# Reordering the shift, the scale chain, the transposes and a weights unit around the half chunks of a quantized matmul

### What does this kernel compute?

```python
def fake_quant(x, scale, zp):
    q = jnp.clip(jnp.round(x / scale + zp), 0.0, 255.0)
    return (q - zp) * scale

# x: (2, 1024, 2048) f32, ctx: (2, 2048, 2048) f32
x = x + jnp.matmul(fake_quant(layernorm(x), s1, z1), fake_quant(ctx, s2, z2))
w = dequantize_3bit(weight_q3, weight_norm).reshape(2048, 2048)
x = x + (jnp.einsum('bsi,oi->bso', layernorm(x), w) + bias)
```

### Which lines change?

ScalarE scales the sum of chunk 1 in front of copying tile 4, and takes its spread term in front of copying tile 5. VectorE finishes the statistics of tile 7 and their scale chain (`x_scale(3)`) in front of the evictions of half chunk 1, and clips tile 6 after the second of them. TensorE spreads chunk 1's shift one tile earlier, and in half chunks 4 to 7 transposes the second row tile after the third product instead of the second. In half chunks 11 and 13 VectorE takes the second part of the context one eviction earlier, and the weights unit and its low half each come earlier by one place.

```diff
             load_x(4, 1)
+            shift_rows(1)
             transposed_x(2, 0, 0)
-            shift_rows(1)
+            spread_shift(1)
             transposed_x(2, 1, 0)
-            spread_shift(1)
             round_x(3, 0, 5)
...
-            x_partial(3, 1, range(0, 2))
+            x_partial(3, 1)
             take_x(2, 1)
             shift_low(1)
-            x_partial(3, 1, range(2, 4))
+            x_scale(3)
             finish_x1(1, 0, 1)
             finish_x1(1, 1, 1)
-            x_scale(3)
+            take_x(3, 0)
             finish_x1(1, 2, 1)
             finish_x1(1, 3, 1)
-            take_x(3, 0)
             take_x(3, 1)
...
                         units = UNITS_AT[h]
+                        early = j == 1 and len(units) == 1
                         take_ctx(h + 2, 0, s + 1, j * 2)
                         finish_x1(h, 0, s)
+                        if early:
+                            take_ctx(h + 2, 1, s + 1, j * 2 + 1)
...
-                        take_ctx(h + 2, 1, s + 1, j * 2 + 1)
+                        if early:
+                            weights_unit(units[-1], 0, units[-1] // 4)
+                        else:
+                            take_ctx(h + 2, 1, s + 1, j * 2 + 1)
                         finish_x1(h, 2, s)
-                        weights_unit(units[-1], 0, units[-1] // 4)
-                        finish_x1(h, 3, s)
-                        weights_low(units[-1], 0, units[-1] * 2, wf)
+                        if early:
+                            weights_low(units[-1], 0, units[-1] * 2, wf)
+                            finish_x1(h, 3, s)
+                        else:
+                            weights_unit(units[-1], 0, units[-1] // 4)
+                            finish_x1(h, 3, s)
+                            weights_low(units[-1], 0, units[-1] * 2, wf)
...
                     if q == 3 and i in (0, 2):
                         transpose_x(2, i // 2)
-            spread_columns(1)
+                    if q == 3 and i == 2:
+                        spread_columns(1)
...
-                        if h in (4, 5, 6, 7) and i < 2:
-                            transpose_x(h, i)
+                        if h in (4, 5, 6, 7) and i % 2 == 0:
+                            transpose_x(h, i // 2)
```

### Where does the old version spend its time?

The page is one execution under the profiler, slowest core; times in us unless marked ns, Lnnn a source line. Parts: engine busy times, 40 slices in busy tenths (PEclk is TensorE's granted clock), DMA queues, the critical chain, the costliest instruction groups (busy, mean ns, idle before and its releaser), DMA issues.

```text
span 977.0 us, 11749 instructions
## 1 busy us (share of the span) xinstructions
PE 933.1 (96%) x4856; PEld 435.0 (45%) x4856; DVE 522.2 (53%) x940; ACT 244.8 (25%) x164; POOL 129.2 (13%) x146
## 2 busy tenths in 40 slices
PE   0989999979999999999999999999999999999998
PEld 0444454534444444444444444444444444444443
DVE  5867684686887987855454533515245251431111
ACT  3855777334454222211111101011010110100000
POOL 0000000352000000015222333030320302000000
PEclk9999999998999999999999999999999999999999
DMA  7996975897459731146986846555455553423110
GB/s 295 401 337 231 329 260 196 296 395 297 152 138 164 173 85 45 44 151 198 212 203 195 228 149 161 146 188 129 145 157 145 181 143 111 105 63 78 53 43 32
DMA packets 129688, 172.27 MB, mean 176 GB/s; under 512 B 76144, under 2 KB 78192, under 8 KB 123376
## 3 DMA queue, kind: packets, MB, share of 16 engines
q1 hardware_dynamic: 42192, 87.83, 28.9%
q10 hardware_dynamic: 80160, 50.34, 19.3%
q0 software_dynamic: 7296, 33.56, 9.7%
HBM read 104.60 MB, written 50.33 MB: 159 GB/s over the span
## 4 chain that ended last, share of the span: by engine, by line
PE 90%; DVE 1%; ACT 1%; issue 1%; DVEq 0%
PE acc L1135 23%; PE acc L1136 23%; PE acc L1134 23%; PE acc L1098 19%; PE tpB L1068 1%; DVE scratch L797 1%; PE psC L1091 1%; PE tpA L1068 0%; ACT W L459 0%; PE tpW L1106 0%; ACT full L449 0%; ACT full L439 0%; PE tpA L1082 0%; PE tpW L1082 0%; PE tpB L1082 0%
## 5 line engine op out<-in xcount | busy, mean ns | idle before, releaser
L1134 PE MATMUL acc<-W,yT 128*128 128x512 f16 x1024 | 388.1, 379 | 0.0
L1135 PE MATMUL acc<-W,yT 128*128 128x512 f16 x1024 | 388.1, 379 | 0.0
L1136 PE MATMUL acc<-W,yT 128*128 128x512 f16 x1024 | 388.1, 379 | 0.0
L1098 PE MATMUL acc<-W 128*128 128x512 f16 x1024 | 232.8, 384 | 2.1 <-DVE resid L715 2.1
L1003 DVE SCALAR_TENSOR_TENSOR resid<-acc,drv,resid 128x512 f32<-128x512 f32 x64 | 48.1, 751 | 299.7 <-PE acc L1136 298.8
L1136 PEld LDWEIGHTS acc<-W,yT 128*128 128x128 f16 x1024 | 100.2, 98 | 120.8
L1134 PEld LDWEIGHTS acc<-W,yT 128*128 128x128 f16 x1024 | 100.2, 98 | 120.6
L1135 PEld LDWEIGHTS acc<-W,yT 128*128 128x128 f16 x1024 | 100.2, 98 | 120.6
L1098 PEld LDWEIGHTS acc<-W 128*128 128x128 f16 x1024 | 98.9, 99 | 122.3 <-issue 11.2
L439 ACT ACTIVATE full<-yT,par,drv 128x2048 int16<-128x2048 f32 x32 | 66.9, 2089 | 20.2 <-DVE W L697 10.6
L509 ACT ACTIVATE rows<-full,small 128x2048 f16<-128x2048 f32 x6 | 23.2, 3872 | 187.7 <-DMA yT<-rows 112.8
(11 more groups left out here) (136 smaller groups left out, 594.3 us busy)
## 6 DMA issues: line engine op xcount, KB each, us to landing
yT<-in_ctx ACTq DMA_DIRECT2D x24, 1024.0 KB, 7.6
x_scratch<-resid SPq DMA_DIRECT2D x64, 256.0 KB, 3.9
resid<-x_scratch SPq DMA_DIRECT2D x64, 256.0 KB, 4.2
out<-resid SPq DMA_DIRECT2D x64, 256.0 KB, 2.5
W<-in_x SPq DMA_DIRECT2D x8, 1024.0 KB, 12.5
yT<-in_ctx SPq DMA_DIRECT2D x8, 1024.0 KB, 13.5
W<-in_x ACTq DMA_DIRECT2D x8, 1024.0 KB, 7.2
full<-x_scratch SPq DMA_DIRECT2D x6, 1024.0 KB, 7.2
```

The costliest lines, as they stand in the source:

```text
L1098: last = nc.tensor.matmul(acc[i][:, :], u1T_rows(s // NC, r, None)[:, t * P:(t + 1) * P], u2[:, s % 2, t, :], start=(t == 0), stop=(t == T ...
L1134: nc.tensor.matmul(acc[bank][:, :], yh, wh, start=(t == 0), stop=False)
L1135: nc.tensor.matmul(acc[bank][:, :], yh, wl, start=False, stop=False)
L1136: last = nc.tensor.matmul(acc[bank][:, :], yl, wh, start=False, stop=(t == T - 1))
```

### What were the times without the change?

| what | value |
|---|---|
| median of 3 runs | 975.32 us (973.73 to 978.84) |
| profiled execution, its own time | 978.88 us |
| its span | 977.0 us |
| TensorE (PE) busy | 933.1 us, 96% |
| VectorE (DVE), ScalarE (ACT), GpSimd (POOL) busy | 522.2, 244.8, 129.2 us |
| PE waits in 45 to 76 us | 2.7 us for DVE rows (L691), 2.1 us for DVE resid (L715) |
| PE waits in 76 to 200 us, transposes for ACT's copies (L459) | tpA 3.6 us in 2 waits, tpB 0.4 us in 2 |
| PE waits in 200 to 310 us | 5.7 us for DVE misc (L704), once, 0.9 us for DVE W (L697) |
| granted clock in 76 to 140 and in 140 to 172 us | 0.96 and 1.00 |

### Faster or slower?

The kernel now needs 0.62% less time.

The changed kernel takes 970.32 us (median of 6 runs, 968.91 to 971.04) against 976.0 us (median of 6, 973.73 to 978.84). The ratio is 0.9938, 95% interval 0.9920 to 0.9956: 976.0 x 0.0062 = 6.1 us faster, with 4.3 to 7.8 us in the interval. The forecast was 7.6 us. The profiled execution took 970.6 us, its span is 968.7 us.

A forecast was written before the change was run, and what follows sets the result against it. TensorE was taken as busy almost throughout the first 220 us, its short waits to be won: 5.2 + 5.1 - 1.1 - 1.6 = 7.6 us, with VectorE limiting 182 to 220 us; forecast 967.7 us, between 963.5 and 972.

The forecast's parts named there:

- The border: Border of chunks 1 and 0: 1.2 us of the first wait, 2.7 of the second, about 1.3 of slow clock; 5.2 won.
- slow clock behind the second wait: Border of chunks 1 and 0: eight transposes take 1.03 us against 0.61 at full speed; about 1.3 us of slow clock won.
- Half chunks 4 and 6: Second tile's transposes need no longer wait 1.78 us for copies: 3.6 us, plus about 1.5 for slower matmuls, 5.1 won.
- slower matmuls behind the first wait: Half chunks 4 and 6: about 1.5 us won from slower matmuls behind the first of the two 1.78 us waits.
- Half chunk 5: Last rounded part of the context, ready at 138.04 and used at 140.58, copied 3.6 us later: 1.1 us lost.
- Half chunk 7: Weight transposes need both copies of tile 15, which now start just ahead of them: about 1.6 us lost.
- The weights unit: Moved in half chunks 11 and 13, it meets no wait of TensorE: 0 us.
- The stage from 182 to 220 us: VectorE is the limit there and starts from TensorE's column sums, so it moves along with the earlier arrival.
- this stage takes a constant part of the gain back: Rival in the experiments: a stage behind 180 us, VectorE-limited, takes back a constant part of any earlier arrival; no chance given.

### Why the prediction came out, and which of its steps were off

**The main cause.** TensorE hardly waits any more at the border of chunks 1 and 0 (a chunk is 512 columns of the context, a half chunk is one chunk against four row tiles): 0.80 us once, instead of 2.11 and 2.73 us. Eight traces were taken, of the kernel before (twice), of the changed kernel, and of kernels with parts of the change. From the transposes of row tile 4, ahead of the border (61.70 us in the changed kernel's trace), to the column sums of chunk 2 TensorE needs 36.66 us in the four with the change at the border, and 41.06 to 41.07 us in three of the four without it: 4.4 us. The fourth, the trace shown of before, needs 42.42 us. With the border alone the kernel is 3.8 us faster (2.3 to 5.3 by the interval). Moving the transposes shortens, at full clock, the stretch from the column sums of chunk 2 to those of chunk 3 from 34.83 to 33.47 us, and that from chunk 3 to chunk 4 from 36.62 to 36.09 us: 1.9 us. Together that is 6.3 us, where 6.1 (4.3 to 7.8) are measured.

**The border, forecast at 5.2 us, gave 4.4.** The reading was that the eviction of tile 4 hung on ScalarE copying tile 4 ahead of the shift, and that the scale chain of tiles 6 and 7 could run in the time VectorE was idle; 0.9 us of the first wait were to stay, and 0.80 stayed. That was right, and its 3.9 us (1.2 + 2.7) were if anything too low. The other 1.3 us of the term were slow clock behind the second wait, read from the trace shown of before. In the three other traces without this part of the change the clock is down behind the first wait instead (0.83 in 66 to 76 us); the product there takes 5.17 to 5.30 us instead of 3.61, the second wait is 1.17 or 1.04 us instead of 2.73, and no time is lost to the clock.

**Half chunks 4 and 6, forecast at 5.1 us, gave 4.7.** The wait of 1.78 us for the copies was real in both, with a smaller one of 0.22 us behind it. With the transposes moved, the first transposes of the next half chunk start 20.26 us behind the column sums (in half chunk 4 of the changed kernel at 118.62 against 98.36 us) instead of 22.59 or 22.60 (in the second trace of before at 125.38 against 102.79), so 2.3 us come free in each. The other 1.5 us of the term were slower matmuls behind the first wait. They were read from the trace shown of before, an execution of 978.88 us; in a second trace of the same kernel, of 974.75 us, the granted clock there was 1.00 and the stretch from chunk 2 to chunk 3 1.64 us shorter (36.47 against 34.83). This, with the 1.3 us at the border, is the step that was mis-sized: 2.8 us of clock loss of one execution were put into a sum that is compared with a median.

**Half chunk 5, forecast to lose 1.1 us, lost 1.0, but for another reason, and the near number is luck.** Of the 2.33 us from half chunk 4 only 1.36 reach the column sums of chunk 3 (34.83 - 33.47). But 0.7 us are lost there with the transposes in the old place too: the stretch from chunk 2 to 3 takes 33.46 us with half chunk 5's transposes moved and 33.19 us without, so their place costs 0.27 us. The forecast took the slack (2.54 us between the last rounded part of the context and its use) from the trace shown of before, where the copies waited for TensorE; in the second trace it is 1.68 us (ready at 135.94, used at 137.62), and half chunk 4 uses it up. ScalarE is what is late, and it does not come earlier with TensorE: the last rounded part of chunk 3 is ready at 131.70 us with the border alone, and with half chunk 4 faster at 131.77 or 131.67 us, with half chunk 5's transposes in either place. So a wait of 0.90 us stands in the trace, but putting the transposes back only moves it to another instruction.

**Half chunk 7, forecast to lose 1.6 us, cost 1.81 us:** the stretch from chunk 3 to 4 takes 36.09 us with its transposes moved and 34.28 us without. The mechanism was as said: the weight transposes wait for both copies of tile 15, which start only after the transposes that now stand just ahead. With the transposes of half chunks 5 and 7 put back the kernel took 967.73 us, ratio 0.9912, against 0.9938 for the whole change. The terms as the traces give them add up to 4.4 + 4.7 - 1.0 - 1.8 = 6.3 us, against the 7.6 forecast.

**The weights unit, forecast at 0, gave 0:** with it alone the kernel took 976.06 against 976.1 us; the interval (ratio 0.9980 to 1.0022) leaves room for 2 us either way.

**The stage from 182 to 220 us moves along, as forecast, but with a spread of its own.** From the column sums of chunk 4 to the second matmul the traces need 126.5 to 129.6 us, with and without the change. What varies is how VectorE's operations fall against GpSimd's additions, and in the eight traces most of the spread goes with one operation of VectorE, the product of the weights unit just ahead of the spread of chunk 5 (the matmul by which TensorE spreads that chunk's shift): where it takes 3.81 us the stretch is 128.7 to 129.6 us (the trace shown of before, the transposes alone, the whole change, the whole change with the transposes of half chunks 5 and 7 put back), and where it takes 1.21 to 2.28 us, 126.5 to 127.5 us. In the changed kernel it runs beside the additions (VectorE and GpSimd, timeline):

```profile
195.68 1.21 DVE L797 SCALAR_TENSOR_TENSOR scratch<-scratch 128x1024 f32<-128x1024 int32 x1
...
204.09 3.81 DVE L797 SCALAR_TENSOR_TENSOR scratch<-scratch 128x1024 f32<-128x1024 int32 x1
...
204.32 2.48 POOL L383 TENSOR_TENSOR W<-W,rows 128x512 f32<-128x512 f32 x2
...
210.99 0.61 PE L1121 MATMUL psC<-misc,ones_h 128*128 128x512 f16 x1 [5.58 <-DVE misc L704]
```

With the transposes of half chunk 7 put back, the additions start 0.68 us after it, and it takes 1.21 us:

```profile
202.63 1.21 DVE L797 SCALAR_TENSOR_TENSOR scratch<-scratch 128x1024 f32<-128x1024 int32 x1
...
203.31 2.88 POOL L383 TENSOR_TENSOR W<-W,rows 128x512 f32<-128x512 f32 x2
```

The Trainium skill (SBUF — State Buffer, Who interferes with whom) has VectorE and GpSimd share a port pair, and an instruction of VectorE with two inputs there contend with one of GpSimd that reads there; with 3.81 against 1.21 us beside the additions of 2.48 us the trace agrees. Which of the two is held up does not follow from the starts alone: with the border alone the additions start 0.05 us after it, and there it takes 1.22 us and they take 3.53:

```profile
203.56 1.22 DVE L797 SCALAR_TENSOR_TENSOR scratch<-scratch 128x1024 f32<-128x1024 int32 x1
...
203.61 3.53 POOL L383 TENSOR_TENSOR W<-W,rows 128x512 f32<-128x512 f32 x2 [6.44 <-DMA rows<-in_x]
```

That this stage takes a constant part of the gain back does not fit: the longest stretch, 129.6 us, is that of the kernel before. Why the operation is stretched in a given execution was not settled; GpSimd's additions start when their loads land, and those times differ from trace to trace. With one trace of most kernels, it is also open whether moving the transposes makes the stretching more frequent.

**The last step back.** In the changed kernel's trace TensorE waits 1.6 us for the third chunk of the weights behind 328 us, which the trace shown of before does not have. Such a wait is also in the second trace of before (1.0 us), with the border alone (1.0 us) and with the weights unit alone (1.9 us), so it is not the change alone that makes it. In the changed kernel VectorE, which prepares these weights, had waited 1.93 us for the residual's load; that this is the cause is not shown.

### What carries over to other kernels?

Take a second trace before a clock loss of a few us goes into a sum: the stretches at full clock repeated to 0.01 us, the slow clock behind the waits did not. When a wait is removed, the slack of the next half chunk read from the old trace no longer holds, since the helper engine keeps its own pace; ask there which engine will be last once TensorE comes earlier. And when a block of work is moved later to give a helper time, look for what waits on its end: here moving the transposes paid in two half chunks and cost 1.8 us in the one where the next instruction needed their copies.

### What did the runs show of the hardware?

The drop of the granted clock follows a wait of TensorE, but not always the same one. In the trace shown of before it came behind the second wait at the border (0.86 in 76 to 84 us) and again in half chunk 4 (0.86 in 110 to 122 us), in the other three traces with the old border behind the first wait (0.83 in 66 to 76 us) and then not again before 172 us. The wait of 1.78 us in half chunk 4 lowered the clock in one of the four traces that have it. After the first wait of 2.11 us one product took 5.17 us in the second trace of before and 3.61 us in the first. In the changed kernel, with one wait of 0.80 us at the border, the clock stayed at 1.00 from 45 to 172 us, the wait of 1.63 us in half chunk 7 included.

Executions of one and the same kernel before ran from 970.88 to 979.45 us, about 0.9%, so that differences of 2 us needed the traces' stretches, and not the medians, to be told.
